# SiLU by tanh in two halves, and the dt replicate moved to the end of TensorE's slot

## The edit

ScalarE no longer computes SiLU in one ACTIVATE over u and z. The copies out of PSUM are scaled by 0.5, ScalarE takes tanh of the u half in slot 17 and of the z half in slot 18, and VectorE forms (tanh + 1) * half with one operation a half, in slots 18 and 31. On TensorE the replicate of dt moves behind the state sum and the side matmuls of the slot. The x projection moves from slot 21 to 19, dt, B and C move with it, and the first matmul of the next first FFN from slot 31 to 30, whose relu and square now go through xz. The prologue keeps SiLU.

```diff
-        X_T, X_FIN, X_STACK = 9, 9, 2
-        X_U = (NT - 1, 0, 1, 2, 3, 4, 5, 6, 7)
+        X_T, X_FIN, X_STACK = 9, 10, 2
+        X_U = (NT - 2, 0, 1, 2, 3, 4, 5, 6, 7)
...
-        Y_Z, Y_SILU, Y_XP = (17, 17), 18, 21
-        Y_DT, Y_EX, Y_LG, Y_TM, Y_HI = (21, 24), (21, 25), (22, 27), (23, 28), (24, 29)
-        Y_DT2, Y_DTU, Y_SPLIT, Y_LO = (23, 28), (24, 29), (25, 30), (25, 30)
-        Y_B, Y_C = 26, 28
+        Y_Z, Y_TANH, Y_SILU, Y_XP = (15, 17), (17, 18), (18, NT - 1), 19
+        Y_DT, Y_EX, Y_LG, Y_TM, Y_HI = (20, 24), (20, 25), (21, 27), (22, 28), (23, 29)
+        Y_DT2, Y_DTU, Y_SPLIT, Y_LO = (22, 28), (23, 29), (24, 30), (24, 30)
+        Y_B, Y_C = 22, 27
...
-        W_ST, W_NORM, W_XN, W_T, W_SWT, W_FIN, W_ADD = 7, 8, 9, 10, 18, 1, 2
+        W_ST, W_NORM, W_XN, W_T, W_SWT, W_FIN, W_ADD = 7, 8, 9, 10, 18, 0, 1
...
-        Y0_SLOT, SUM_LAG, A_AHEAD = 19, 5, 3
+        Y0_SLOT, SUM_LAG, A_AHEAD = 20, 5, 3
...
             def ordered_down(m, j):                      # TensorE
+                hidden = xz[:, 1, :] if j == 0 else hid[j % 2][:]
...
+                    if k == Y_XP:                        # TensorE, side work of the slot
+                        project((silu_ok, m + 1), [xpT[:, h, :] for h in range(HV)], [u_[1 - p][h] for h in range(HV)])
...
                     elif more(n):                        # TensorE, iteration
                         replicate_dtu(n + 1, k + 2 - NT)
-                    if k == Y_XP and "x" in parts:
-                        project((silu_ok, n + 2), [xpT[:, h, :] for h in range(HV)], [u_[1 - p][h] for h in range(HV)])
-                    if k == Y_XP:
-                        replicate_dt(n, k + A_AHEAD - 1)
-                    elif k == Y_XP - 1:
-                        pass
-                    elif k + A_AHEAD < NT:
-                        replicate_dt(n, k + A_AHEAD)
-                    elif more(n):
-                        replicate_dt(n + 1, k + A_AHEAD - NT)
                     if k == SUM_LAG - CG and n > 0:
                         state_sum(n - 1, NT // CG - 1)
                     if k >= SUM_LAG and (k - SUM_LAG) % CG == 0:
                         state_sum(n, (k - SUM_LAG) // CG)
                     side_slot(k, n, p, parts)
-                    if k == Y_XP:
-                        replicate_dt(n, k + A_AHEAD)
                     if k == X_U[0] and n < NB - 2:
                         ordered_up(n + 2, 0, p)
+                    if k + A_AHEAD < NT:
+                        replicate_dt(n, k + A_AHEAD)
+                    elif more(n):
+                        replicate_dt(n + 1, k + A_AHEAD - NT)
...
-                            act.activation(xz[:, h, :], conv_bank[h][:], ACT.Identity, bias=conv_b[:, h:h + 1]).then_inc(xz_ok, 1)
+                            act.activation(xz[:, h, :], conv_bank[h][:], ACT.Identity, bias=half_b[:, h:h + 1], scale=0.5).then_inc(xz_ok, 1)
...
-                    if k == Y_SILU:
+                    if k == Y_TANH[0]:
+                        act.preload_act_table_set("exp_and_others")
                         act.wait_ge(xz_ok, m * HV + HV)
-                        act.wait_ge(zc_ok, m * HV + HV)
...
-                        act.activation(uz[1 - p][:], xz[:], ACT.Silu).then_inc(silu_ok, 1)
+                        act.activation(uz[1 - p][:, 0:HV, :], xz[:, 0:HV, :], ACT.Tanh).then_inc(tanh_u_ok, 1)
+                    if k == Y_TANH[1]:
+                        act.wait_ge(zc_ok, m * HV + HV)
+                        act.activation(uz[1 - p][:, HV:2 * HV, :], xz[:, HV:2 * HV, :], ACT.Tanh).then_inc(tanh_z_ok, 1)
                         act.preload_act_table_set("natural_log_exp_and_others")
-                    if k == Y_XP - 2:
+                    if k == Y_XP:
                         act.wait_ge(full["x"], use_x(m, UY_DTL) + 1)
...
+                    if k == Y_SILU[0]:                   # VectorE
+                        dve.wait_ge(tanh_u_ok, m)
+                        dve.scalar_tensor_tensor(uz[1 - p][:, 0:HV, :], uz[1 - p][:, 0:HV, :], 1.0, xz[:, 0:HV, :], ALU.add, ALU.mult).then_inc(silu_ok, 1)
+                    if k == Y_SILU[1]:
+                        dve.wait_ge(tanh_z_ok, m)
+                        dve.scalar_tensor_tensor(uz[1 - p][:, HV:2 * HV, :], uz[1 - p][:, HV:2 * HV, :], 1.0, xz[:, HV:2 * HV, :], ALU.add, ALU.mult).then_inc(silu_z_ok, 1)
```

More of the change, by code:

```diff
@@ L72, in build_program @@
         conv_b = sb("conv_b", [P, HV])
+        half_b = sb("half_b", [P, HV])
         a_neg = sb("a_neg", [P, NT])
@@ L197, in build_program @@
         oT_ok = {c: sem(f"oT_{c}") for c in C}
-        half = {s: sem(f"half_{s}") for s in ("silu",)}
         x1_ok = sem("x1"); out_ok = sem("out_ready"); stored = sem("stored")
         ln_ok = sem("ln"); qy_ok = sem("qy"); lq_ok = sem("lq"); ry_ok = sem("ry"); xm_ok = sem("xm"); rsq_ok = sem("rsq")
-        xmT_ok = sem("xmT"); xz_ok = sem("xz"); conv_full = [sem(f"conv_full{h}") for h in range(HV)]; zfull_ok = sem("zfull"); zc_ok = sem("zc"); silu_ok = sem("silu")
+        xmT_ok = sem("xmT"); xz_ok = sem("xz"); conv_full = [sem(f"conv_full{h}") for h in range(HV)]; zfull_ok = sem("zfull"); zc_ok = sem("zc"); silu_ok = sem("silu"); silu_z_ok = sem("silu_z"); half_silu = sem("half_silu"); tanh_u_ok = sem("tanh_u"); tanh_z_ok = sem("tanh_z")
         dbl_ok = sem("dbl"); B_ok = sem("B"); C_ok = sem("C")
@@ L229, in build_program @@
         UG_T, UG_GATE = 0, 1
-        UX_MM, UX_FIN, UY_T, UY_DTL, UY_DT, UY_B, UY_C = 0, 9, 10, 11, 12, 14, 15
-        X_T, X_FIN, X_STACK = 9, 9, 2
-        X_U = (NT - 1, 0, 1, 2, 3, 4, 5, 6, 7)
+        UX_MM, UX_FIN, UY_T, UY_DTL, UY_DT, UY_B, UY_C = 0, 9, 10, 11, (12, 14), 13, 15
+        X_T, X_FIN, X_STACK = 9, 10, 2
+        X_U = (NT - 2, 0, 1, 2, 3, 4, 5, 6, 7)
         X_D = (0, 1, 2, 3, 4, 5, 6, 7, 8)
@@ L281, in build_program @@
         block = ctx.enter_context(nc.Block())
-        N_TWO, N_SP, N_ACT, N_MEMSET, N_SETUP = 2, 15, 8, 2, 8
+        N_TWO, N_SP, N_ACT, N_MEMSET, N_SETUP = 2, 15, 8, 2, 9
         @block.sync
@@ L437, in ordered_down @@
                 pe.wait_ge(hid_ok["x"], m * (E + 1) + j + 1)
-                last = pe.matmul(pAcc[:], w2T[:, first_order[j], :], hid[j % 2][:], start=(j == 0), stop=(j == E))
+                if j == 0:
+                    pe.wait_ge(oT_ok["x"], m)
+                    if later(m - 2):
+                        pe.wait_ge(oT_ok["w"], m - 2)
+                hidden = xz[:, 1, :] if j == 0 else hid[j % 2][:]
+                last = pe.matmul(pAcc[:], w2T[:, first_order[j], :], hidden, start=(j == 0), stop=(j == E))
                 last.then_inc(hid_used["x"], 1)
@@ L559, in side_slot @@
                             pe.matmul(conv_bank[h][:], inzT[:, h * P:(h + 1) * P], xmT[:], start=True, stop=True).then_inc(zfull_ok, 1)
+                    if k == Y_XP:
+                        project((silu_ok, m + 1), [xpT[:, h, :] for h in range(HV)], [u_[1 - p][h] for h in range(HV)])
                     for h in range(HV):
                         if k == Y_DT[h]:
-                            read = (dbl_ok, m + 1) if h == 0 else (rl_ok, m * HV + 1)
+                            read = (dbl_ok, m + 1) if h == 0 else (B_ok, m + 1)
                             project(read, [dtT[:, h * P:(h + 1) * P]], [dbl[0:RK, :]])
                     if k == Y_B:
-                        project((rl_ok, m * HV + HV), [state_sel[ROW_B:ROW_B + NS, :]], [dbl[ROW_B:ROW_B + NS, :]])
+                        project((rl_ok, m * HV + 1), [state_sel[ROW_B:ROW_B + NS, :]], [dbl[ROW_B:ROW_B + NS, :]])
                     if k == Y_C:
-                        project((B_ok, m + 1), [state_sel[ROW_C:ROW_C + NS, :]], [dbl[ROW_C:ROW_C + NS, :]])
+                        project((rl_ok, m * HV + HV), [state_sel[ROW_C:ROW_C + NS, :]], [dbl[ROW_C:ROW_C + NS, :]])
             def last_up(j):
@@ L694, in prologue @@
                 for h in range(HV):
-                    pe.wait_ge(half["silu"], h + 1)
+                    pe.wait_ge((half_silu, silu_ok)[h], 1)
                     last = pe.matmul(bank["x"][0:XR, :], xpT[:, h, :], u_[0][h], start=(h == 0), stop=(h == HV - 1))
@@ L773, in ordered_hidden @@
                     act.wait_ge(full["x"], use_x(m, UX_MM) + 1)
-                    act.activation(tS[0][:], bank["x"][:], ACT.Relu).then_inc(relu_ok["x"], 1)
+                    if m == 1:
+                        act.wait_ge(silu_z_ok, 1)
+                    act.activation(xz[:, 0, :], bank["x"][:], ACT.Relu).then_inc(relu_ok["x"], 1)
                     act.wait_ge(relu_ok["x"], m + 1)
+                    act.activation(xz[:, 1, :], xz[:, 0, :], ACT.Square).then_inc(hid_ok["x"], 1)
+                    return
                 else:
@@ L853, in side_slot @@
                             act.wait_ge(zfull_ok, m * HV + h + 1)
-                            act.activation(xz[:, HV + h, :], conv_bank[h][:], ACT.Copy).then_inc(zc_ok, 1)
-                    if k == Y_SILU:
```

(16 more changed lines are left out.)

## The computation

```python
x = x + 0.5 * ffn(layernorm(x))                  # 8 experts and a shared one, relu squared
# mamba(rmsnorm of layernorm(x)):
x_branch, z_branch = split(out @ in_proj_w.T)    # 256 channels each
x_conv = silu(causal_conv4(x_branch) + conv_b)   # u
dt_low, B_ssm, C_ssm = split(x_conv @ x_proj_w.T)
dt = softplus(dt_low @ dt_proj_w.T + dt_proj_b)
h = exp(dt * A) * h + (dt * u) * B_t             # scan over 512 steps, 16 states a channel
y = (einsum('bdn,bn->bd', h, C_t) + u * D) * silu(z_branch)
x = x + rmsnorm(y @ out_proj_w.T + residual)
x = x + 0.5 * ffn(layernorm(x))
```

## Baseline

| what | value |
|---|---|
| median of 3 runs | 893.49 us (892.95 to 896.74) |
| profiled execution: its own time, its span | 892.94 us, 891.1 us |
| PE, DVE, ACT, POOL busy | 726.3, 684.6, 501.1, 435.1 us |
| mean granted clock of TensorE | 0.894 |
| first and last scan start | 92.1 and 843.7 us |

### Its profile

How to read it: one execution, slowest core, us unless ns; L and a number is a source line. 1 busy time by engine, 2 the same in 40 slices (tenths; PEclk the granted TensorE clock), 3 DMA queues, 4 the chain that set the end, 5 groups by cost and what they waited for, 6 DMA issues and landing times. The chain is left out here.

```text
span 891.1 us, 8684 instructions
## 1 busy us (share of the span) xinstructions
PE 726.3 (82%) x2360; PEld 319.1 (36%) x2360; DVE 684.6 (77%) x1271; ACT 501.1 (56%) x951; POOL 435.1 (49%) x406
## 2 busy tenths in 40 slices
PE   1863878787899888997899888997899788866957
PEld 1321333244334443343434442443334333332322
DVE  1433798689968996988868896898778986999852
ACT  1437455746576647755576647755575557643412
POOL 0000356665656454754656454844656565756500
PEclk9976788888899979997899979997999989977979
DMA  4304301130045003420134004420233002402002
GB/s 155 101 1 112 88 1 56 44 102 0 19 146 134 13 0 116 134 60 0 56 120 134 0 1 131 127 52 0 95 91 111 1 1 94 99 8 64 32 13 107
DMA packets 32978, 58.41 MB, mean 66 GB/s; under 512 B 6081, under 2 KB 15521, under 8 KB 32929
## 3 DMA queue, kind: packets, MB, share of 16 engines
q1 hardware_dynamic: 31776, 56.15, 21.3%
q10 hardware_dynamic: 1152, 1.70, 0.5%
HBM read 38.70 MB, written 2.36 MB: 46 GB/s over the span
## 5 line engine op out<-in xcount | busy, mean ns | idle before, releaser
L1351 POOL TENSOR_TENSOR pS<-hS,Crep 128x512 f32<-128x512 f32 x256 | 327.0, 1278 | 327.7 <-DVE hS L1036 327.1
L1036 DVE TENSOR_TENSOR_SCAN hS<-aS,pU 128x512 f32<-128x512 f32 x256 | 309.4, 1209 | 4.0 <-ACT aS L722 4.0
L468 PE MATMUL pU<-stk,rep_sel 128*128 128x512 f32 x256 | 165.2, 645 | 73.0 <-DVE hS L1036 67.5
L722 ACT ACTIVATE aS<-pA,a_neg 128x512 f32<-128x512 f32 x256 | 174.0, 680 | 80.1 <-PE pA L459 78.8
L1028 DVE TENSOR_TENSOR pU<-pU,Brep 128x512 f32<-128x512 f32 x256 | 175.9, 687 | 23.5 <-PE pU L468 23.3
L459 PE MATMUL pA<-stk,rep_sel 128*128 128x512 f32 x256 | 121.3, 474 | 18.6 <-ACT aS L722 18.5
L468 PEld LDWEIGHTS pU<-stk,rep_sel 128*128 128x128 f32 x256 | 52.9, 207 | 160.6 <-DVE hS L1036 110.9
L476 PE MATMUL pY<-pS,sum_sel 128*32 128x512 f32 x512 | 83.2, 727 | 0.7 <-POOL pS L1351 0.7
L434 PE MATMUL bank_x<-xnT_x,w1T 128*128 128x512 f32 x126 | 69.6, 635 | 11.4 <-ACT Crep L1003 10.0
L780 ACT ACTIVATE hid<-tS 128x512 f32<-128x512 f32 x63 | 39.8, 632 | 67.3 <-DVE tS L1148 63.6
L459 PEld LDWEIGHTS pA<-stk,rep_sel 128*128 128x128 f32 x256 | 54.3, 212 | 64.9 <-ACT aS L722 38.7
(11 more groups left out here) (237 smaller groups left out, 975.9 us busy)
## 6 DMA issues: line engine op xcount, KB each, us to landing
wbc<-w_dram SPq DMA_DIRECT2D x64, 512.0 KB, 4.9
stk<-lo SPq DMA_DIRECT2D x64, 128.0 KB, 2.3
stk<-hi_dt SPq DMA_DIRECT2D x32, 128.0 KB, 2.3
stk<-hi_du SPq DMA_DIRECT2D x32, 128.0 KB, 2.3
x_in<-in_x SPq DMA_DIRECT2D x8, 256.0 KB, 7.3
out<-x SPq DMA_DIRECT2D x7, 256.0 KB, 2.3
w1T<-in_w1T ACTq DMA_DIRECT2D x2, 256.0 KB, 4.0
w2T<-in_w2T ACTq DMA_DIRECT2D x2, 256.0 KB, 12.2
```

Source lines behind the costliest of these rows:

```text
L468: pe.matmul(pU[g % 3][:], rep_sel[:, s, :], stk[1][h][:, q, :], start=True, stop=True).then_inc(durep_ok, 1)
L722: act.activation(aS[k % 4][:], pA[:], ACT.Exp, scale=a_neg[:, k:k + 1]).then_inc(dA_ok, 1)
L1036: dve.tensor_tensor_scan(hS[k % 4][:], aS[k % 4][:], pU[g % 3][:], 0.0, ALU.mult, ALU.add).then_inc(h_ok, 1)
L1351: pool.tensor_tensor(pS[k % 8][:], hS[k % 4][:], Crep[p][:], ALU.mult).then_inc(p_ok, 1)
```

## Forecast, written ahead of the run

Bound by an in-order chain across four engines. Of some 9.4 us of holes a block 6 go, VectorE gives 2.5 to 2.8 back, net 3.3; over seven blocks 23 us, predicted 872 us, range 858 to 891.

## On the chip

Slower: a run takes 6.4% more time than it did.

The changed kernel takes 950.15 us (median of 4 runs, 949.57 to 954.22); the kernel before took 893.22 us beside it. The ratio is 1.064, 95% interval 1.0598 to 1.0682: 57 us slower. The profiled execution took 949.57 us with a span of 947.7 us.

A forecast was written before the change was run, and what follows sets the result against it.

The forecast's parts named there:

- The step that failed: TensorE's expert slots: with dt's replicate last, the up matmul stands one matmul earlier and VectorE's relu finds it sooner; no separate size.
- The rival: ScalarE's dA waits for a replicate behind the side matmuls, holding up everything behind; added 2.8 us stay, about 910 us; slower 0.11.
- The holes of the SiLU chain: VectorE idle 5.32 us before the slot's first expert matmul and 2.4 a block before the residual sum; 6 of 9.4 go.
- the net 3.3 us forecast: Per block: 6 us of holes go, VectorE gives 2.5 to 2.8 back for its added operations, net 3.3 us.
- The forecast's own sum: Net 3.3 us a block, over seven blocks 23 us; predicted 872 us.
- Tanh of one half: ScalarE's tanh of the u half alone, estimated at about 1.0 us, half of SiLU's 1.91 us ACTIVATE.
- The two added VectorE operations: Two operations of 1024 columns on VectorE, at most twice 0.69 us each, so at most 2.8 us a block.

## Looking back

### Why the prediction was wrong

**The outcome.** The forecast was 872 us, faster; the kernel took 950.15 us, 6.4% slower. The main cause is the place of one matmul. The change puts TensorE's replicate of dt behind the slot's side matmuls, and ScalarE issues the exponential that reads it ahead of its own side work. With that replicate alone put back in front the kernel took 876.0 us; with it put last in the kernel before (the special order around the x projection goes with it), that went from 889.29 to 963.18 us. Both ways it costs 74 us. What makes the place matter is ScalarE's program order: with the replicate left last and only the exponential issued behind ScalarE's side work, the kernel took 875.45 us in a single run.

**The step that failed** is the one that took the order for a gain: "With dt's replicate last, the expert's up matmul stands one matmul earlier, so VectorE's relu finds it sooner." It follows the up matmul alone, and even for this one the gain did not come: VectorE's relu of the last FFN's experts waited 26.0 us for its up matmul, and 22.3 with the replicate in front. Beside the up there is a down matmul, and it needs the square that ScalarE forms behind the exponential. Before, TensorE issued replicate, up, down: the replicate of slot k+1 went out ahead of the down matmul that waits for slot k's square, so a round of replicate, exponential, square and down matmul was spread over two slots. After, it issued up, down, replicate: the replicate of slot k+1 comes behind that down matmul, so the round closes in every slot. From slot 26 to slot 27, with one expert each, a round takes 2.64 us, and the down matmul's weight load waits 1.04 us of it for the square. ScalarE's wait for the replicate rose from 78.8 to 353.0 us, TensorE's waits for squares from 30.5 to 127.6 us, and a block in mid-run from 99.0 to 105.7 us.

**Where the time is lost.** The waits for squares are the most visible and not the dear ones. VectorE carries the scan, and the expert slots 23, 24 and 26 take 2.31 us from scan to scan with the replicate last or in front. The dear slots have other side work that passes between ScalarE and TensorE: the gate of the last FFN (in a block in mid-run slots 11 and 12 take 3.2 us more) and the softplus of dt (slot 28, 2.2 us more). VectorE is idle for 68 us more than with the replicate in front; 33.5 of them are its waits for the gates, 13 that in the softplus.

**The rival had the right mechanism and too small a price.** It was named in one sentence, that the exponential now waits behind the side matmuls and holds up everything behind it, at about 910 us, and the slower side got a chance of 0.11. It priced only the 2.8 us a block that VectorE gets more. The time of the wait itself was left at zero, though the exponential waits for the replicate in 224 of its 256 times and not only around SiLU. The last block shows it without any SiLU: 72.2 us before, 79.5 after, 73.6 with the replicate in front.

**The scan has slack, its neighbours do not.** The exponential is made three slots ahead of its scan, so a late replicate looks harmless, and for the scan it was: no idle time stands before any scan in the profile after. What had no slack were instructions queued behind it.

**The holes of the SiLU chain** were read rightly. In the changed kernel with the replicate back in front the 5.32 us hole of VectorE ahead of the first expert's relu, which the SiLU chain made, is 1.78 us, and that of 2.4 us ahead of the residual sum is gone. In the timeline of that kernel:

```profile
431.89 1.23 DVE L1219 SCALAR_TENSOR_TENSOR uz<-uz,xz 128x1024 f32<-128x1024 f32 x1 [3.47 <-ACT uz L864]
442.40 0.69 DVE L1145 SCALAR_TENSOR_TENSOR tS<-bank_w,wbc 128x512 f32<-128x512 f32 x1 [1.78 <-PE bank_w L417]
```

A hole the forecast did not have appeared, 3.47 us a block, because VectorE's first tanh operation stands in slot 18 and waits for ScalarE's table load (1.28 us) and tanh. The two holes above shrank by some 5.9 us, as forecast, and the rest of VectorE's idle time in the block, the new hole apart, by 2.9 us, of which the forecast said nothing. In all, VectorE's idle time in a block in mid-run fell from 99.0 - 82.7 = 16.3 to 95.7 - 84.7 = 11.0 us, 5.3 less where 6 were expected, its busy time rose by 2.0 us where up to 2.8 were, and the block went from 99.0 to 95.7 us. That is the net 3.3 us forecast, but in part by luck, as items that it did not have cancel. The total came to 13 us and not to 23, mainly because only four of the blocks gained that much: the first two take 92.7 and 97.4 us from first scan to first scan against 91.1 and 96.7 before, the seventh 93.7 against 95.7, the last 73.6 against 72.2. The forecast's own sum gives 893.5 - 23 = 870.5 us and not 872, which changes nothing.

The Trainium skill, Perfetto Trace Analysis, section "Optimizing Scalar/DVE Operations", says that where Scalar or Vector instructions are not saturated but cause bubbles on other engines, breaking them up may let work finish sooner. The traces agree as far as they go: with TensorE's replicate in front, SiLU split and the side work moved to earlier or later slots with it, a block fell from 99.0 to 95.7 us; no run splits SiLU and moves nothing else. Part of the bubble went to VectorE, the 3.47 us.

**The estimates of single durations.** Tanh of one half was put at 1.0 us and takes 1.06. The two added VectorE operations were put at no more than 1.4 us each; the first takes 1.23, the second 2.19 in six of its seven times in the changed kernel and 1.57 once. The second is up to 0.8 us a block over the bound, some 5 us in all, and does not bear on the sign.

### What to carry to other kernels

When an instruction is moved later in one engine's program, look at what its reader is and at everything that stands behind that reader in the reader's own program. If the moved instruction now stands behind one that waits for such a follower, the pieces form a loop that closes once a slot; add up its lengths and compare with the slot. Then go through the other side work that passes between the same two engines, and look at which late result the busiest chain, here VectorE's, waits for: that need not be the longest wait of the profile. If the order on the one engine is wanted, move the reader back on the other engine too: here that alone took the kernel from 950 to 875 us, in a single run.

### What the runs showed of the hardware that had not been expected

The same VectorE operation on 1024 columns takes 1.23 us in slot 18, where GpSimd stands idle, and 2.19 us in slot 31, where GpSimd works beside it. The timeline of the changed kernel around the slow one:

```profile
500.18 1.25 POOL L1384 TENSOR_TENSOR lo<-dt,hi_dt 128x512 fp32r<-128x512 f32 x1
500.33 2.19 DVE L1222 SCALAR_TENSOR_TENSOR uz<-uz,xz 128x1024 f32<-128x1024 f32 x1
...
501.41 2.26 POOL L1364 TENSOR_TENSOR pS<-hS,Crep 128x512 f32<-128x512 f32 x1
```

VectorE's operation starts 0.15 us into GpSimd's and ends 1.09 us after that ends at 501.43; the next one of GpSimd takes 2.26 us instead of its mean of 1.30 and ends 1.15 us after VectorE's does. By these times they did not share, they took turns. The Trainium skill, SBUF — State Buffer, section "SBUF: two separate sides", calls the port pair that VectorE and GpSimd share an exclusive lock, held for the whole instruction; a VectorE operation with two SBUF inputs takes it too, against a GpSimd operation that reads SBUF. These rows agree: both inputs of L1222 lie in SBUF, and so do those of GpSimd's two operations.
